# Second attention and gate stage: another order of work on three engines, and four of six chunks by GpSimd

### What is the reference?

```python
x = x + _L1_xattn_ref(_layernorm(x), ctx_1024, ctx_1024, mask, Wq, Wk, Wv, Wo)
x = x + _L1_ffn_ref(_layernorm(x), clip_x, clip_down, w_gate, w_up, w_down)

def _L1_xattn_ref(query, key, value, mask, Wq, Wk, Wv, Wo):   # 16 heads of 64
    scores = einsum('bhqd,bhkd->bhqk', q, k) / sqrt(64) + mask
    attn = softmax(scores, axis=-1)
    ctx = einsum('bhqk,bhkd->bhqd', attn, v)
    return ctx.transpose(0, 2, 1, 3).reshape(...) @ Wo

def _act_fake_quant(x, clip_factor):          # one scale for the whole tensor
    scale = sigmoid(clip_factor) * max(abs(x)) / 127
    return clip(round(x / scale), -128, 127) * scale

def _L1_ffn_ref(x, clip_x, clip_down, w_gate, w_up, w_down):  # 256 -> 704 -> 256
    xq = _act_fake_quant(x, clip_x[0])
    gate = einsum('bsh,ih->bsi', xq, _weight_fake_quant(w_gate))
    up = einsum('bsh,ih->bsi', xq, _weight_fake_quant(w_up))
    h = _act_fake_quant(silu(gate) * up, clip_down[0])
    return einsum('bsi,hi->bsh', h, _weight_fake_quant(w_down))
```

### What was edited?

In the second attention, ScalarE makes the exponentials by head of tile s ahead of the f16 copy of the first part of tile s - 1, and the second part's copy between the exponentials of groups 1 and 2. VectorE takes the first maximum of the tile, and scales it, at the head of its step; the statistics of both LayerNorms follow, then the other maxima and shifts. GpSimd subtracts the low part of the first half behind the small LayerNorm steps. In the gate stage GpSimd makes chunks 1, 2, 4 and 5 and VectorE 0 and 3; SiLU has six buffers instead of three (three of them in a part of xn4 that has been quantised), the copies of up three in turn.

```diff
--- before.py
+++ after.py
@@ -58,6 +58,8 @@
     AG = [(0, 3), (3, 7), (7, NJ)]
     ABANK = [4, 5, 7]
     GATE, UP = (1, 2, 6), (3, 4, 5)
+    SIL = 6
+    BY_POOL, BY_VECTOR = (1, 2, 4, 5), (0, 3)
 
     def chunk_pairs(j):
         return list(range(j * P // PW, min((j * P + P - 1) // PW, NP - 1) + 1))
@@ -287,7 +289,8 @@
         q8 = [wk(GT * D // 4).bitcast(I8) for _ in range(2)]
         qb = [wk(GT * D // 2).bitcast(BF16) for _ in range(2)]
         xqT = wk(NC * NT * P // 2).bitcast(BF16).rearrange("p (g t c n) -> p g t c n", g=NG, t=GT, c=NC)
-        sil = wk(3 * GW).rearrange("p (u t) -> p u t", u=3)
+        freed = xn4[:, :, :].rearrange("p t c -> p (t c)")
+        sil = [wk(GW) for _ in range(3)] + [freed[:, u * GW:(u + 1) * GW] for u in range(SIL - 3)]
         up_copy = wk(3 * GW).rearrange("p (u t) -> p u t", u=3)
         used[0] = 0
         hq8 = [wk(NI * GW // 4).bitcast(I8).rearrange("p (m t) -> p m t", m=NI) for _ in range(2)]
@@ -325,7 +328,7 @@
                   "xn4_ready", "absmax_ready")
         n4 = sems("xmax_steps", "xmax_spread", "x_scale_steps", "x_integers", "x_first_widened", "x_widened_0", "x_widened_1",
                   "xqT_ready_0", "xqT_ready_1", "gate_done", "up_done", "silu_ready", "up_copied",
-                  "h_even_ready", "h_odd_ready", "hmax_ready", "hmax_steps", "hmax_spread", "h_scale_steps",
+                  "h_pool_ready", "h_vector_ready", "hmax_ready", "hmax_steps", "hmax_spread", "h_scale_steps",
                   "h_integers", "h_widened_00", "h_widened_01", "h_widened_10", "h_widened_11",
                   "h_widened_20", "h_widened_21", "down_done", "down_scaled",
                   "out_ready", "out_stored")
@@ -419,8 +422,10 @@
 
         def h_done(g, m):
 
-
-            return n4["h_odd_ready" if m % 2 else "h_even_ready"], g * (NI // 2) + m // 2 + 1
+            if m < 0:
+                g, m = g - 1, m + NI
+            by = BY_POOL if m in BY_POOL else BY_VECTOR
+            return n4["h_pool_ready" if by is BY_POOL else "h_vector_ready"], g * len(by) + by.index(m) + 1
 
         def xqT_ready(g):
 
@@ -635,7 +640,6 @@
                     pool.wait_ge(n["rec3_scaled"], i + 1)
                     scale_probs(0)
                     scale_probs(1)
-                    low(0)
                 ln = slice(0 if is_tile(s + 2) else 1, 2 if is_tile(j) else 1)
                 if ln.start < ln.stop:
                     if is_tile(s + 2):
@@ -654,6 +658,7 @@
                         nc.gpsimd.tensor_scalar(nm4, mv4[:, 0:1], rs34[:, 1:2], -1.0, ALU.mult, ALU.mult)\
                             .then_inc(n["ln4_shift"], 1)
                 if is_tile(i):
+                    low(0)
                     low(1)
                 k = (s - 5) // 2
                 if s % 2 == 1 and 0 <= k < 3:
@@ -668,18 +673,19 @@
                     pool.wait_ge(*xqT_ready(g - 2))
                 nc.gpsimd.dma_start(qb[g % 2], q8[g % 2]).then_inc(x_widened(g)[0], 16)
 
-            def odd_chunks(g):
-                for m in range(1, NI, 2):
+            def pool_chunks(g):
+                for u, m in enumerate(BY_POOL):
+                    k = g * len(BY_POOL) + u
                     pool.wait_ge(n4["silu_ready"], NI * g + m + 1)
-                    pool.wait_ge(n4["up_copied"], g * (NI // 2) + m // 2 + 1)
-                    nc.gpsimd.tensor_tensor(hT[:, m, g * GW:(g + 1) * GW], sil[:, m % 3, :], up_copy[:, m // 2, :],
-                                            ALU.mult).then_inc(n4["h_odd_ready"], 1)
+                    pool.wait_ge(n4["up_copied"], k + 1)
+                    nc.gpsimd.tensor_tensor(hT[:, m, g * GW:(g + 1) * GW], sil[m], up_copy[:, k % 3, :],
+                                            ALU.mult).then_inc(n4["h_pool_ready"], 1)
                     if m == 1 and g + 2 < NG:
                         widen_x(g + 2)
 
             widen_x(1)
             for g in range(NG):
-                odd_chunks(g)
+                pool_chunks(g)
 
             for g in range(NG):
                 for e, half in enumerate(DOWN_HALVES):
@@ -818,14 +824,15 @@
                         act.wait_ge(*landed("aT_high", i - 2))
                     nc.scalar.activation(P16[i % 2][:, 0, cols_], es[i % 2][:, cols_], ACT.Copy).then_inc(n["P16_high"], 1)
 
+                if is_tile(s):
+                    exps_by_head()
                 if is_tile(i):
                     high(0)
                 if is_tile(s):
-                    exps_by_head()
+                    exps(1)
                 if is_tile(i):
                     high(1)
                 if is_tile(s):
-                    exps(1)
                     exps(2)
                 if is_tile(s + 2):
                     act.wait_ge(n["ln3_shift"], s + 3)
@@ -858,28 +865,27 @@
 
             def silu(g, m):
                 act.wait_ge(n4["gate_done"], NI * g + m + 1)
-
-                wait(act, *h_done(g, m - 3))
-                nc.scalar.activation(sil[:, m % 3, :], banks[GATE[m % 3]][:, :], ACT.Silu,
+                if g == 0 and m == 3:
+                    act.wait_ge(n4["x_integers"], 2)
+
+                if g:
+                    act.wait_ge(*h_done(g - 1, m))
+                nc.scalar.activation(sil[m], banks[GATE[m % 3]][:, :], ACT.Silu,
                                      scale=sgx[:, m:m + 1]).then_inc(n4["silu_ready"], 1)
 
             def copy_up(g, m):
+                k = g * len(BY_POOL) + BY_POOL.index(m)
                 act.wait_ge(n4["up_done"], NI * g + m + 1)
-                wait(act, *h_done(g, m - NI))
-                nc.scalar.activation(up_copy[:, m // 2, :], banks[UP[m % 3]][:, :], ACT.Copy, scale=sux[:, m:m + 1])\
+                wait(act, n4["h_pool_ready"], k - 2)
+                nc.scalar.activation(up_copy[:, k % 3, :], banks[UP[m % 3]][:, :], ACT.Copy, scale=sux[:, m:m + 1])\
                     .then_inc(n4["up_copied"], 1)
 
             def silus(g):
-                for m in range(3):
+                for m in range(NI):
                     silu(g, m)
-                copy_up(g, 1)
-                silu(g, 3)
-                silu(g, 4)
-                copy_up(g, 3)
-                silu(g, 5)
-                copy_up(g, 5)
-
-            act.wait_ge(n4["x_scale_steps"], 2)
+                    if m in BY_POOL:
+                        copy_up(g, m)
+
             for g in range(NG):
                 silus(g)
 
@@ -1222,8 +1228,9 @@
                     wait(dve, n["rec3_scaled"], s)
                     v.reciprocal(rec3, sum3).then_inc(n["rec3_ready"], 1)
 
-                if is_tile(s + 2):
-                    stats(n, "ln3", s + 2, st3)
+                if is_tile(s):
+                    largest(0)
+                    scale_largest()
                 if is_tile(s + 1):
                     dve.wait_ge(n["x16_high"], s + 2)
                     v.tensor_tensor(x16[:, 1, :], xn3, x16[:, 0, :], ALU.subtract).then_inc(n["x16_ready"], 1)
@@ -1232,32 +1239,29 @@
                     v.scalar_tensor_tensor(tile(j), banks[6 + j % 2][:, 0:D], unscale[:, 1:2], tile(j), ALU.mult, ALU.add)\
                         .then_inc(n["x_after_attn3"], 1)
                 if is_tile(s + 2):
+                    stats(n, "ln3", s + 2, st3)
+                if is_tile(j):
+                    dve.wait_ge(n["x_after_attn3"], j + 1)
+                    apart(dve)
+                    stats(n, "ln4", j, st4)
+                if is_tile(s + 2):
                     wait(dve, n["ln3_shift"], s + 2)
                     moments(n, "ln3", s + 2, st3, mv3)
-                if is_tile(s):
-                    largest(0)
+                if is_tile(j):
+                    wait(dve, n["ln4_shift"], j)
+                    moments(n, "ln4", j, st4, mv4)
                 if is_tile(s + 2):
                     dve.wait_ge(n["ln3_moments"], s + 3)
                     wait(dve, n["rstd34_ready"], s + 2)
                     v.tensor_scalar(ve34[:, 0:1], mv3[:, 1:2], EPS, XN_SCALE ** -2, ALU.add, ALU.mult)\
                         .then_inc(n["ln3_var_eps"], 1)
-                if is_tile(s):
-                    scale_largest()
-                if is_tile(j):
-                    dve.wait_ge(n["x_after_attn3"], j + 1)
-                    apart(dve)
-                    stats(n, "ln4", j, st4)
-                if is_tile(s):
-                    largest(1)
-                if is_tile(j):
-                    wait(dve, n["ln4_shift"], j)
-                    moments(n, "ln4", j, st4, mv4)
-                if is_tile(s):
-                    shift(1)
                 if is_tile(j):
                     dve.wait_ge(n["ln4_moments"], j + 1)
                     wait(dve, n["rstd34_ready"], s + 2)
                     v.tensor_scalar(ve34[:, 1:2], mv4[:, 1:2], EPS, None, ALU.add).then_inc(n["ln4_var_eps"], 1)
+                if is_tile(s):
+                    largest(1)
+                    shift(1)
                 if is_tile(s):
                     largest(2)
```

(31 more changed lines are left out.)

### What does the profiler show before the change?

The page is one execution under the profiler, slowest core; times in us unless marked ns, Lnnn a source line. Parts: engine busy times, 40 slices in busy tenths (PEclk is TensorE's granted clock), DMA queues, the critical chain, the costliest instruction groups (busy, mean ns, idle before and its releaser), DMA issues. The chain is left out here.

```text
span 661.4 us, 12295 instructions
## 1 busy us (share of the span) xinstructions
PE 554.0 (84%) x3492; PEld 399.9 (60%) x3492; DVE 502.2 (76%) x1454; ACT 361.0 (55%) x952; POOL 358.7 (54%) x520
## 2 busy tenths in 40 slices
PE   3874999999999999957898899999999974888396
PEld 2654877777778787834565666666666653323174
DVE  3585878878887887738888878888888864699666
ACT  1211343343334334336677877777777762687692
POOL 2011443443344345326777988888888882365431
PEclk9956999999999999969999999999999998899779
DMA  8900000000000000052566865565555742432098
GB/s 279 348 23 0 2 1 1 0 0 0 0 0 0 0 0 2 1 148 56 97 119 135 154 120 105 115 116 98 97 104 114 113 87 47 85 81 67 16 325 296
DMA packets 134473, 55.46 MB, mean 84 GB/s; under 512 B 117214, under 2 KB 130069, under 8 KB 134421
## 3 DMA queue, kind: packets, MB, share of 16 engines
q1 hardware_dynamic: 129573, 45.36, 31.4%
q0 software_dynamic: 3744, 9.31, 4.1%
q10 hardware_dynamic: 1104, 0.17, 0.1%
HBM read 12.88 MB, written 4.19 MB: 26 GB/s over the span
## 5 line engine op out<-in xcount | busy, mean ns | idle before, releaser
L1372 PE MATMUL bank<-arena,work 128*128 128x256 f16 (+2 forms) x1536 | 228.5, 302 | 34.3 <-DMA work<-work 34.1
L1372 PEld LDWEIGHTS bank<-arena,work 128*128 128x128 f16 x1536 | 149.1, 99 | 101.9 <-issue 18.8
L1372 PE MATMUL bank<-work 128*128 128x256 f32 (+5 forms) x704 | 136.1, 338 | 11.3 <-POOL work L588 8.4
L565 POOL TENSOR_TENSOR small<-small 128x1 f32<-128x1 f32 x64 | 35.1, 549 | 158.0 <-DVE small L1044 158.0
L1372 PEld LDWEIGHTS bank<-work 128*128 128x128 f32 (+1 forms) x704 | 100.0, 197 | 28.5 <-issue 9.8
L629 POOL TENSOR_TENSOR work<-work 128x770 f16<-128x770 f32 x64 | 86.9, 1357 | 2.5 <-ACT work L819 1.3
L620 POOL TENSOR_TENSOR work<-work,small 128x770 f32<-128x770 f32 x64 | 77.6, 1231 | 2.7
L819 ACT ACTIVATE work<-work 128x770 f16<-128x770 f32 x64 | 46.0, 719 | 52.3 <-POOL work L620 52.1
L802 ACT ACTIVATE work<-bank,small 128x77 f32<-128x77 f32 x160 | 63.7, 409 | 8.4 <-DVE small L1199 8.4
L1215 DVE TENSOR_REDUCE small<-work 128x5 f32<-128x385 f32 x64 | 37.7, 589 | 31.2 <-ACT work L811 31.1
L1192 DVE TENSOR_REDUCE small<-bank 128x5 f32<-128x385 f32 (+1 forms) x96 | 54.1, 564 | 3.2 <-PE bank L1372 3.2
(11 more groups left out here) (163 smaller groups left out, 1018.1 us busy)
## 6 DMA issues: line engine op xcount, KB each, us to landing
work<-work POOLq DMA_DIRECT2D x16, 384.0 KB, 4.3
x_sb<-in_x SPq DMA_DIRECT2D x4, 1024.0 KB, 12.1
out_x<-x_sb SPq DMA_DIRECT2D x8, 512.0 KB, 4.3
work<-work POOLq DMA_DIRECT2D x7, 256.0 KB, 2.3
work<-work SPq DMA_TRANSPOSE x104, 3.5
xn<-xn POOLq DMA_DIRECT2D x3, 384.0 KB, 3.5
arena<-in_L_xattn_Wk SPq DMA_DIRECT2D x1, 1024.0 KB, 9.7
arena<-in_L_xattn_Wq SPq DMA_DIRECT2D x1, 1024.0 KB, 11.4
```

The lines of the kernel that those rows point to most:

```text
L565: nc.gpsimd.tensor_tensor(rs, ve, neghalf, ALU.pow).then_inc(n[tag + "_rstd"], 1)
L1372: return nc.tensor.matmul(o_, l, r, start=start, stop=stop)
```

### How fast was the old version?

| | |
|---|---|
| time, median of 3 runs | 664.71 us (664.4 to 665.04) |
| the profiled execution's own time | 663.29 us |
| its span in the profile | 661.4 us |
| busy: TensorE, VectorE, ScalarE, GpSimd | 554.0, 502.2, 361.0, 358.7 us |

### What was predicted before the run?

TensorE's 7.14 us a tile was to bound the attention (10 us saved) and ScalarE's 6.15 us a group the gate stage (5 us saved): 664.7 - 15 = 649.7 us, range 643 to 660.

### Did it help?

Run time stayed within half a per cent, up by 0.45%.

The changed kernel takes 666.58 us (median of 16 runs, 665.2 to 668.03) against 663.34 us (16 runs of the kernel before beside them): a ratio of 1.0045, 95% interval 1.0033 to 1.0058. It is slower by 3.2 us, where 15 us less had been forecast. The span of its profiled execution is 664.7 us.

What follows compares the result with a forecast made beforehand.

Steps and rivals of the forecast that it cites:

- the new loop of the attention: Second attention: VectorE's order ties the next tile's first maximum to the last reciprocal, a loop through VectorE and GpSimd, about 7.0 us.
- The old loop: Second attention: exponentials start every 7.52 us, as ScalarE idles until GpSimd has scaled the previous tile's first half.
- TensorE's floor of 7.14 us a tile: Second attention: TensorE's busy time per tile, taken as the least a tile can take; 7.15 us was forecast.
- The gate stage: Gate stage: a group of 6.78 us gets 0.6 us shorter in each of 8 groups, 5 us in all.
- ScalarE's wait for GpSimd's buffers: Gate stage: ScalarE and GpSimd wait for each other's buffers; six separate buffers take ScalarE's wait away.
- ScalarE's term: Gate stage: one more copy of 0.68 us takes ScalarE from 5.49 to 6.17 us; it sets about 6.15 a group.
- VectorE's term: Gate stage: one product of 0.74 us moves from VectorE to GpSimd, leaving VectorE 5.55 us busy a group.
- The way to the other side: Second attention: VectorE's small steps between maxima delay the second shift and ScalarE; 7.8 us a tile, 668 us; slower: chance 0.07.

### Why was the prediction wrong?

**The main cause.** In the changed order, VectorE's subtraction of the f16 high part from x (two operands in SBUF) starts 0.07 us after GpSimd's scaling of the probabilities, and does not run until GpSimd's instruction is done: 1.71 us instead of 0.40, in each of the last 17 of 32 tiles. VectorE has become the engine that sets the loop (busy 96% of the stretch), so a tile takes 7.95 us instead of 7.52. With the same order, but this operation reading PSUM for one operand (it takes 0.42 us beside GpSimd; the low part is left out for this) and the maximum's scaling moved to ScalarE, a tile took 6.94 us and the kernel 646.7 against 664.8 us. With all arithmetic kept and GpSimd's first scaling cut in two, the subtraction took 1.06 us where it was held, a tile 7.3 us and the kernel 652.0. Neither kernel goes back to the old order; what they change is whether, and for how long, VectorE can be held up by GpSimd. Against the kernel before, measured beside each, the changed kernel took 3.2 us more, the one with the scaling cut in two 12.8 us less, and the one with neither operation exposed 18.1 us less.

The Trainium skill, page SBUF — State Buffer, section Who interferes with whom, states such a rule: VectorE and GpSimd share a pair of SBUF ports under an exclusive lock, a VectorE instruction with two SBUF inputs contends with a GpSimd one that reads SBUF, and issue order decides which of them blocks. The trace agrees: 0.07 us behind GpSimd's start 1.71 us, with one input in PSUM 0.42. The same section of the Trainium skill also counts single-source operations such as `tensor_scalar` among those that can contend, when they run in a mode that uses both ports. The trace agrees that such an operation is held, though not in which mode it runs: the scaling of five f32 numbers took 0.23 us alone and up to 1.53 behind a GpSimd scaling.

**The step that failed** is the one that sized the new loop of the attention. It took the operations at the durations that they had in the kernel before and put the loop at about 7.0 us a tile, so the time in which GpSimd holds VectorE up stood in it at nothing. Those durations belong to the places where the operations stood. Before, the subtraction began in the short time in which GpSimd had the reciprocal to wait for and scaled nothing. The change put the first maximum and its scaling ahead of it, and so moved it behind GpSimd's start. In place of nothing the hold was 1.3 us a tile in 17 tiles; without it and that of the small scaling a tile took 6.94 us, so the rest of the 7.0 was near. Forecast for the attention: 10 us less. Measured with the attention's new order alone: 8.5 us more (673.2 against 664.8).

The trace of before had a sign of it, which I did not read. The scaling of the maximum took 403 ns in the median but 231 at the least, for five numbers, and its end fell within 0.02 us of the end of GpSimd's first scaling, 393.08 us in this tile (the timeline, VectorE; the chain that ended last, GpSimd; and the view of that source line):

```profile
391.33 0.40 DVE L1229 TENSOR_TENSOR work<-work 128x256 f16<-128x256 f32 x1
...
392.69 0.40 DVE L1199 TENSOR_SCALAR small<-small 128x5 f32<-128x5 f32 x1
```

```profile
391.56 1.52 POOL work L620
```

```profile
L1199 DVE TENSOR_SCALAR small<-small x32: 231/403/1131, 295.8 to 534.9; 128x5 f32<-128x5 f32 x32
```

The subtraction had started at 391.33, 0.23 us ahead of GpSimd's scaling. Those 0.23 us were all that kept it short. The change put the maximum (0.50 us) and its scaling (0.23) ahead of it, and moved statistics of 0.37 us behind it, so that it starts 0.84 us after the reciprocal's start instead of 0.45.

**The old loop**, in which ScalarE stood idle until GpSimd had scaled half of the tile before, was read rightly as what the new order would remove. In the tiles read after the change (416 to 427 us) the chain holds neither GpSimd's scaling nor the exponentials, and with the two stalls out of the way a tile is 0.58 us shorter than before (6.94 against 7.52).

**TensorE's floor of 7.14 us a tile** was too high. It was its busy time per tile in three tiles of the kernel before. Over fifteen tiles that was 7.09 us, and 6.97 in the kernel with the stalls out of the way, where a tile took 6.94 in most tiles. A busy time read from a loop with waits was no floor here; what made it shorter is not shown.

**The gate stage** was forecast 5 us shorter, with ScalarE setting 6.15 us a group. With this part alone the kernel was 7.4 us faster (656.96 against 664.36). The direction was right, and so was one part of the mechanism: ScalarE's wait for GpSimd's buffers is gone. The sizes were off. In the changed kernel the six groups from the second on took 5.92 us in the mean, 0.86 less than before, and the first group, from its first product to that of the next, 7.46 instead of 8.82.

- ScalarE's term was too large. Its ten operations take 0.68 to 0.82 us each, but start 0.57 us apart while it has work, as a next one starts before the one ahead has ended. It was busy 5.7 to 5.95 us a group and not 6.17; adding a full 0.68 us for the tenth counted that overlap as work.
- VectorE's term was too small. It was put at 5.55 us and was busy for nearly all of each of these groups, up to 6.00 us, and the chain that ended last runs on it from 582.5 to 598.9 us. The reason is in part the same hold. The quantisation of x, which reads one tensor in SBUF, took 1.12 us instead of 0.74 where it started behind a GpSimd product, and GpSimd's next product, which started behind the quantisation, 1.55 instead of 1.27. The first line is from the kernel before, the others from the changed one:

```profile
581.80 0.74 DVE L1295 TENSOR_SCALAR work<-xn,small 128x1024 int8<-128x1024 f32 x1
...
594.78 1.12 DVE L1299 TENSOR_SCALAR work<-xn,small 128x1024 int8<-128x1024 f32 x1
595.48 1.55 POOL L681 TENSOR_TENSOR arena<-work 128x512 f32<-128x512 f32 x1
```

So the gate stage gained more than forecast, but not with ScalarE as the one engine that sets it.

**The way to the other side** named in the prediction, small steps that hold up the second shift until a tile takes 7.8 us, came near in size (7.95 us and 666.6 us against 668) but not in cause: the other steps between the two maxima took their usual times, and one of them, the subtraction, took four times its usual time.

### What carries over to other kernels?

A duration read from a trace holds for the place where the operation stood. Before moving a VectorE operation that reads SBUF twice, or a small SBUF to SBUF one, look at what GpSimd runs at the new place: if it has started, the operation's time is the rest of GpSimd's instruction plus most of its own (here 1.43 + 0.28 us), and it shows as busy time and not as a wait. Where both stand behind one and the same result the order can repeat every turn, so a few hundredths of a microsecond decide over many of them. The way out that kept all arithmetic here is a shorter GpSimd instruction. One operand in PSUM took the hold away as well, but was run only with the low part left out, and the move of the small scaling to ScalarE only together with it.

### What did the runs show of the hardware?

- Only the GpSimd instruction that is running holds VectorE's operation, not the next in its queue: with the second scaling following at once, the subtraction still ran behind the first (1.71 us, and 1.06 us when the first was halved).
- The hold goes both ways. Beside GpSimd's products the quantisation of x took 1.12 us instead of 0.74, and the GpSimd product that started behind it 1.55 instead of 1.27.
- The smallest operation is held too. The scaling of five numbers took 0.23 us free and up to 1.53 us behind GpSimd, and it sits right ahead of the exponentials; with only the subtraction freed, it was held 1.1 to 1.3 us in five of the last 17 tiles.
- The stall was stable in the changed kernel: from tile 15 on it was there in every tile, as GpSimd's scaling and VectorE's operations stand behind the same reciprocal. Why it set in at that tile is not shown. With GpSimd's first scaling cut in two it came and went: 9 of the last 17 subtractions were held.
